# Handing planes from VectorE to TensorE one at a time in a fused attention and lookup-table FFN kernel

### Which function is being tuned?

```python
xn = _layernorm(x)                       # x: (2, 4096, 2048)
# attention with relu feature maps, 16 heads of 128
Q = relu(proj(Wq, bq)) * decay; K = relu(proj(Wk, bk)) * decay; V = proj(Wv, bv)
KV = einsum('bhnd,bhne->bhde', K, V); Ksum = K.sum(axis=2)
Z = 1.0 / (einsum('bhnd,bhd->bhn', Q, Ksum)[..., None] + EPS)
attn = (einsum('bhnd,bhde->bhne', Q, KV) * Z) @ Wo.T + bo
# FFN whose three weight matrices (5504 x 2048) are indices 0..15 into a table
gate = einsum('bsh,oh->bso', xn, lut[gate_idx])
up   = einsum('bsh,oh->bso', xn, lut[up_idx])
ffn  = einsum('bso,ho->bsh', silu(gate) * up, lut[down_idx])
return x + attn + ffn
```

### What does the change do?

`g_vec_a` waits before every plane until the plane four before it has been used, and `g_pe` waits before every plane until that one is ready. In B2 and B5a `g_pe` for the tiles of the first slice is called before the stage's first projection group and no longer behind it: for B2 that slice has no tile, for B5a it has one (tile 84). In B5b the identity matmul that opens accumulator t of a new quarter waits for the eviction of accumulator t, no longer for all eight.

```diff
@@ g_vec_a
             for v in range(16):
                 p = a * 16 + v
-                if v % 4 == 0 and p >= 4:
-                    vector.wait_ge(s_pm, p)
+                if p >= 4:
+                    vector.wait_ge(s_pm, p - 3)
                 i = vector.tensor_scalar(planes[v % 4][:], gb[:], float(v),
                                          lutb[:, v : v + 1], ALU.is_equal, ALU.mult)
                 inc(i, "s_pl", s_pl, 1)
@@ g_pe
             for v in range(16):
-                if v % 4 == 0:
-                    tensor.wait_ge(s_pl, a * 16 + v + 4)
+                tensor.wait_ge(s_pl, a * 16 + v + 1)
                 if v == 0:
                     tensor.wait_ge(s_gv, k)
@@ B2, tensor
                 bwait(tensor)
+                for k in g_slice(GB2, 0, 32):
+                    g_pe(tensor, k)
                 tensor.wait_ge(s_sc, SB2 + DC + 1)
...
-                        for k in g_slice(GB2, u, 32):
-                            g_pe(tensor, k)
+                        if u > 0:
+                            for k in g_slice(GB2, u, 32):
+                                g_pe(tensor, k)
@@ B5a, tensor
                 bwait(tensor)
+                for k in g_slice(GB5a, 0, 16):
+                    g_pe(tensor, k)
                 u = 0
...
-                        for k in g_slice(GB5a, u, 16):
-                            g_pe(tensor, k)
+                        if u > 0:
+                            for k in g_slice(GB5a, u, 16):
+                                g_pe(tensor, k)
@@ B5b, tensor
                 for q in range(4):
-                    if q > 0:
-                        tensor.wait_ge(s_ve, VB5 + 8 * q)
                     for t in range(8):
+                        if q > 0:
+                            tensor.wait_ge(s_ve, VB5 + 8 * (q - 1) + t + 1)
                         i = tensor.matmul(ps8[t][:], eye_sb[:], ...
```

### What does the profiler show before the change?

One profiled execution on the slowest core, in us unless ns is written; L12 is line 12 of the kernel. 1 busy time (PEld: TensorE's weight loads), 2 busy tenths in 40 slices (PEclk: granted clock), 3 DMA queues, 4 the chain that ended last, 5 costly groups with the idle time before them and its releaser, 6 DMA issues. The chain is left out here.

```text
span 5954.3 us, 44285 instructions; the slowest of 8 cores (5903.5 to 5954.3 us)
## 1 busy us (share of the span) xinstructions
PE 3880.9 (65%) x16705; PEld 1590.6 (27%) x16705; DVE 2954.0 (50%) x3433; ACT 522.8 (9%) x715; POOL 414.7 (7%) x428
## 2 busy tenths in 40 slices
PE   0798889887443466665555552666666888886665
PEld 0333333333111122222222220222222333332222
DVE  0788868884442244444444441444344588884000
ACT  4222222221001100000000001001000000000000
POOL 0000000000000000000000000000010000000000
PEclk9999999998777799998787886876788999998988
DMA  7111111110111100000000002002000222221222
GB/s 241 56 42 46 50 38 45 50 43 25 37 43 71 69 22 22 21 22 21 22 21 22 22 21 71 21 22 74 16 25 21 82 78 84 74 87 37 74 80 85
DMA packets 91149, 297.86 MB, mean 50 GB/s; under 512 B 11639, under 2 KB 33655, under 8 KB 79673
## 3 DMA queue, kind: packets, MB, share of 16 engines
q1 hardware_dynamic: 59484, 185.19, 9.3%
q0 software_dynamic: 31456, 109.86, 5.2%
HBM read 218.98 MB, written 76.02 MB: 50 GB/s over the span
## 5 line engine op out<-in xcount | busy, mean ns | idle before, releaser
L223 PE MATMUL ps_acc<-plane,eye_sb 128*128 128x512 bf16 x5056 | 1452.4, 452 | 1053.8 <-DVE plane L205 1053.8
L205 DVE TENSOR_SCALAR plane<-gb,lutb 128x2048 bf16<-128x2048 bf16 x1264 | 953.4, 818 | 1301.8 <-PE ps_acc L223 1298.3
L223 PEld LDWEIGHTS ps_acc<-plane,eye_sb 128*128 128x128 bf16 x5056 | 546.3, 112 | 1951.5 <-issue 1626.9
L162 DVE TENSOR_TENSOR wt<-wt,plane 128x2048 bf16<-128x2048 bf16 x750 | 918.8, 1225 | 57.6 <-issue 2.1
L508 PE MATMUL ps_rot<-wk_bf,xnT_sb 128*128 128x512 bf16 x2048 | 533.0, 420 | 43.6 <-ACT xnT_sb L472 43.6
L159 DVE TENSOR_SCALAR plane<-gb,lutb 128x2048 bf16<-128x2048 bf16 x750 | 560.4, 747 | 0.0
L520 PE MATMUL ps_rot<-wv_bf,xnT_sb 128*128 128x512 bf16 x2048 | 464.2, 380 | 0.0
L1106 PE MATMUL ps<-arena 128*128 128x512 bf16 x1376 | 327.6, 383 | 82.4 <-DMA arena<-w2h 82.4
L211 DVE CAST wt<-ps_acc 128x2048 bf16<-128x2048 f32 x79 | 181.0, 2292 | 358.7 <-PE ps_acc L223 358.7
L508 PEld LDWEIGHTS ps_rot<-wk_bf,xnT_sb 128*128 128x128 bf16 x2048 | 206.6, 106 | 335.2 <-issue 163.7
L1120 DVE TENSOR_TENSOR xo<-ps,xo 128x512 f32<-128x512 f32 x32 | 22.1, 692 | 497.7 <-PE ps L1106 430.0
(11 more groups left out here) (92 smaller groups left out, 1841.5 us busy)
## 6 DMA issues: line engine op xcount, KB each, us to landing
xt<-xb SPq DMA_DIRECT2D x32, 1024.0 KB, 4.8
gi<-g POOLq DMA_DIRECT2D x86, 256.0 KB, 3.8
w0h<-wt POOLq DMA_DIRECT2D x43, 512.0 KB, 3.0
w1h<-wt POOLq DMA_DIRECT2D x43, 512.0 KB, 3.0
w2h<-wt POOLq DMA_DIRECT2D x43, 512.0 KB, 3.0
arena<-w2h SPq DMA_DIRECT2D x172, 128.0 KB
xt<-wkT SPq DMA_DIRECT2D x16, 1024.0 KB, 5.7
xt<-wvT SPq DMA_DIRECT2D x16, 1024.0 KB, 6.0
```

The source lines that it names most:

```text
L162: vector.tensor_tensor(wt[:], wt[:], planes[v % 2][:], ALU.add)
L205: i = vector.tensor_scalar(planes[v % 4][:], gb[:], float(v), lutb[:, v : v + 1], ALU.is_equal, ALU.mult)
L223: i = tensor.matmul(ps_acc[:, j4 * 512 : (j4 + 1) * 512], eye_sb[:], planes[v % 4][:, j4 * 512 : (j4 + 1) * 512], start=(v == 0), stop=(v ...
```

### How fast was the old version?

| | |
|---|---|
| time, median of 2 (lowest, highest) | 5940.38 us (5938.03, 5942.74) |
| the profiled execution's own time | 5955.81 us |
| its span, slowest core | 5954.3 us |
| TensorE matmul busy | 3880.9 us (65%) |
| VectorE busy | 2954.0 us (50%) |
| ScalarE busy | 522.8 us (9%) |
| GpSimd busy | 414.7 us (7%) |
| mean granted TensorE clock, that core | 0.860 |

### What happened to the run time?

New time over old: 0.8142, so faster.

The kernel after took 4878.1 us (median of 12 runs, 4820.15 to 4995.58), the kernel before 5943.0 us beside it. The ratio of after to before is 0.8142, 95% interval 0.8104 to 0.8180; times 5943.0 that is 4839 us. The prediction was 4845 us. The ratio leaves out executions in which the cores of a die took clearly longer at a lower granted clock, and the plain median holds them, so it is higher.

What follows compares the result with a forecast made beforehand. From about 1470 to 4640 us, strict alternation of VectorE's planes and TensorE's matmuls was taken to set the time. Savings of 873 + 216 + 25 = 1114 us, less some 20 us, gave 4845 us, between 4740 and 5010 us.

Steps and rivals of the forecast that it cites:

- the inner waits of 3.00 us: In the plane-adding stretch, TensorE's three waits of 3.00 us a tile between groups of four planes go: 711 us.
- the first wait of each tile: In the plane-adding stretch, about 2.1 us a tile of TensorE's first wait for planes goes: 162 us.
- The clock: The 5056 plane matmuls run mostly at full clock once idle gaps shrink, 1236 us in all: a saving of 216 us.
- the 1141 us: Time of the 5056 plane matmuls at full clock; a twelfth of extra time left made it 1236 us.
- The first tile of the output projection: In the output-projection stage the first tile moves into the wait of mostly 92 us for weights: worth 25 us.
- GpSimd's cast: Where VectorE builds planes, GpSimd's cast slows them: some 20 us taken off the gain.
- No contention between TensorE and VectorE: VectorE's planes beside busy TensorE aren't slowed; the same operation had a mean of 747 ns in the earlier stage.
- Moving tiles ahead of the Q projection: Before the Q projection this moves no tile, since that slice is empty: no gain.
- The eased waits of the last stage: In the last stage, the eased waits give nearly nothing.
- The way to no gain: Lower clock stays throughout: a plane costs TensorE about 1.7 us, a tile 30.6 us, kernel near 5850 us; no separate chance.

### Why was the prediction right?

**Main cause.** The kernel went from 5943 to 4839 us because TensorE and VectorE now work at the same time. Before, TensorE and VectorE took turns in groups of four planes: neither could work while the other did. With a handover after each plane TensorE's wait for planes over 79 tiles fell from 1053.8 to 177.0 us, 876.8 us of a gain of about 1104 us (5943 us less 4839). The prediction took 873 us for it: 711 us from the inner waits of 3.00 us, and 162 us from the first wait of each tile. That it is the overlap was shown by doing each half alone. With only VectorE's wait made finer the kernel took 5319.7 us, with only TensorE's 5113.1 us (one run each), and in both the inner wait was 1.01 us where it had been 3.00: in one case TensorE waits for the last plane of the group, in the other for the first. Only both together take the inner wait away. With this handover alone, and nothing else of the change, the profiled kernel took 4846.1 us, and the four stages in which TensorE adds planes (B1, B2, B3 and B5a) were 1104.2 us shorter on core 0, where the whole change made them 1120.5 us shorter.

**The clock.** The prediction said that matmuls at half rate after long gaps would mostly go, 216 us. The 5056 plane matmuls fell by 262 us, from 1452.4 to 1190.3. Eight matmuls in a row took 1.89 us and sixteen 3.61 us, so at the full clock a step is (3.61 - 1.89) / 8 = 0.215 us, and a fresh start costs 1.89 - 8 x 0.215 = 0.17 us. An estimate from these two: all steps make 5056 x 0.215 = 1087 us. Before there were 316 starts, 54 us, which leaves 1452 - 1087 - 54 = 311 us of lower clock. After there are about 79 starts, 13 us, which leaves 90 us. So the clock gave some 221 us, and some 41 us came from fewer restarts. The term that was mis-sized is the 1141 us that the prediction took for all matmuls at the full clock: it was counted from batches of sixteen and held their 316 starts, which the change also removes. The prediction also took the lower clock to come from the long gap around the cast. Behind the short inner waits of 3.00 us it came too: on core 4, 90 of 228 such batches took more than 3.61 us. The clock is a cause of its own: with TensorE's idle time filled by matmuls that add nothing and the turns left as they were, the real matmuls fell by 174.5 us and the kernel took 0.9675 of the time before (0.9590 to 0.9759), against 0.8142.

The Trainium skill (TensorE: Matmul & The Clock Gate, What's actually happening) says that TensorE runs at half rate by default and activity releases the full rate. The trace agrees: in the kernel with the filled waits sixteen matmuls took 6.57 us after 7.28 us of idleness, and 3.61 us where they began 0.41 us behind other matmuls.

**The first tile of the output projection.** The prediction gave 25 us for moving it into the first wait for weights. With the handover alone, so without the move, that stage took 648.0 us on core 0, with it 631.0 us: 17.0 us. The prediction doesn't say what its 25 us is made of; a tile took 31.7 us before. With the new handover TensorE spends 13.99 us on this tile where it stays behind the first projection group, so there is less of it to hide.

**A wait that the prediction left out.** In the output-projection stage the second half of the weights is loaded once the last projection group of the first half is done, and only the two tiles behind that group hide the load. The tiles are shorter now, so less of the load is hidden: TensorE's wait for it grew from 11.7 to 43.4 us on core 0. This gives back 31.7 us, more than the moved tile earns, and it appears with the handover alone too (45.8 us).

**GpSimd's cast.** The prediction took off 20 us, since VectorE's planes are slower beside GpSimd's index cast. They are: in stage B3 of the kernel after, six planes across one such cast take 5.97 us, where six at 0.69 us would take 4.11 us. But TensorE ran 63 matmuls in a row across it without a wait: it had planes in stock, and it began that tile at the lower level, 0.42 us a matmul, so that it needed a new plane only every 1.7 us. Over all tiles the waits for planes fell by 876.8 us, where 873 us was predicted without the 20 us, so the term should have been about zero. The Trainium skill (SBUF — State Buffer, Who interferes with whom) says that tensor_scalar, VectorE's operation here, can enter modes that use a pair of ports shared with GpSimd, and that whichever of the two issues first then blocks the other. The trace agrees in size: the delay of 1.86 us is one index cast, 1.90 us.

**No contention between TensorE and VectorE.** Planes were never built beside matmuls in this stretch before; the prediction argued from the earlier stage that this costs nothing. A plane beside matmuls takes as long as one without: the median of one is 753 ns in the kernel after and was 748 ns before (core 4; 747 ns on average in the earlier stage).

**The rest.** Moving tiles ahead of the Q projection moves none, and that stage took 612.2 us with it and 611.9 us without. The eased waits of the last stage gave nothing that can be seen: 517.1 us with them, 517.2 us without, although TensorE's wait for evictions fell from 69.8 us in the kernel before to 52.9 us (core 4). Its wait for the weights of the accumulation behind them rose from 82.4 to 90.5 us on that core, and in the code that accumulation still needs all eight accumulators; that this is the whole reason is not shown.

**The way to no gain did not occur.** It was that the lower clock stays throughout, so that a tile takes 30.6 us. Tiles in a row took 20.1 us from cast to cast, and over all 79 tiles matmuls and waits for planes made 17.3 us a tile. The terms on core 4 close: in the four stages 876.8 us of waits for planes and 262.1 us of matmuls, and 5.9 us of faster projection matmuls, less 4.5 us and 3.8 us of longer waits for weights, make 1136.5 us; the stages are 1137.0 us shorter.

**How much of the close hit is luck.** The mechanism and its price, 873 us, were right. The other terms were off by more than the 6 us between 4845 and 4839 us: 46 us too little for the matmuls (262 against 216), 20 us too much for GpSimd's cast, 8 us too much for the moved tile, and 31.7 us for the second half of the weights left out. They partly cancel. The measured ratio itself is known to within 23 us.

### What carries over to other kernels?

Where two engines share a ring of buffers, look whether waits are per buffer or per group: two rows that read "A waits for B" and "B waits for A" with similar totals, and a timeline in which they alternate, mean that the ring works as one buffer. The fix has to be made on both sides, and its worth is the inner waits counted from the timeline, plus what a continuous stream gives back in restarts and clock. If only one side can be changed, here it was the consumer's wait that paid more: 5113.1 us against 5319.7 us, since it also shortens the first wait of a tile. Then look at which loads had been hidden by the stretch that you shorten.

### What did the runs show of the hardware?

- Matmuls with zero weights kept TensorE at its full rate: all 232 batches of sixteen behind twelve of them took 3.61 us. With 3.00 us of idleness in their place 90 of 228 batches took longer.
- In the two kernels with one side's wait made finer, all 466 batches of sixteen that began behind 1.01 us of idleness took 3.61 us (core 0 of each).
- In the kernel after, behind 3.38 us of idleness, the first 11 of 63 matmuls took 16.73 - 12.09 = 4.64 us, 0.42 us each, at a granted clock of 0.50, which is 1.2 GHz; the other 52 took 12.09 us, 0.23 us each, and from 1 us into them the granted clock was 1.00, 2.4 GHz. The line that shows the second part of that run (start us, us):

```profile
2507.66 12.09 PE L222 MATMUL ps_acc<-plane,eye_sb 128*128 128x512 bf16 x52
```

- What remains of the lower clock in the kernel after is about 90 us in all, by the estimate above. A second accumulator could close the gap at the cast; that was not tried.
